# Expert results stored by slot and gathered by the recurrence, with joint transposes and rounding in both expert loops

**Profile.** How to read it: one execution, slowest core, us unless ns; L and a number is a source line. 1 busy time by engine, 2 the same in 40 slices (tenths; PEclk the granted TensorE clock), 3 DMA queues, 4 the chain that set the end, 5 groups by cost and what they waited for, 6 DMA issues and landing times. The chain is left out here.

```text
span 1300.1 us, 36135 instructions
## 1 busy us (share of the span) xinstructions
PE 1116.3 (86%) x14378; PEld 826.7 (64%) x14378; DVE 850.4 (65%) x1837; ACT 609.8 (47%) x1297; POOL 598.2 (46%) x604
## 2 busy tenths in 40 slices
PE   6999999873999997879998989889886748999960
PEld 4778787653888886545555555555555537888860
DVE  4677776677455554676978778697763584555537
ACT  4666666352333331254665737465552523333324
POOL 4556565222577774506245151524411215777750
PEclk9999999996999998999999999999997969999995
DMA  8342320059433333100110101010000493333338
GB/s 302 127 155 77 121 83 34 2 201 333 162 103 105 103 104 98 34 33 4 34 35 3 34 4 34 3 34 3 3 2 3 158 331 127 105 102 102 106 114 347
DMA packets 50687, 125.54 MB, mean 97 GB/s; under 512 B 7648, under 2 KB 26848, under 8 KB 47712
## 3 DMA queue, kind: packets, MB, share of 16 engines
q1 hardware_dynamic: 36896, 86.00, 18.5%
q0 software_dynamic: 13632, 37.24, 9.0%
HBM read 79.44 MB, written 43.78 MB: 95 GB/s over the span
## 5 line engine op out<-in xcount | busy, mean ns | idle before, releaser
L1152 POOL DMA_INDIRECT ffn_xs<-xn_rows,ffn_from_row x142 | 138.2, 973 | 108.7 <-DVE ffn_second_y_at L1568 66.0
L1160 POOL DMA_INDIRECT y_rows<-ffn_ys,ffn_to_row x142 | 139.9, 985 | 71.9 <-DVE ffn_ys L1614 37.1
L1596 DVE TENSOR_TENSOR ffn_act_in<-ffn_silu_g,ffn_ps_h 128x256 f32<-128x256 f32 x142 | 59.7, 420 | 158.0 <-ACT ffn_silu_g L1209 158.0
L1327 PE MATMUL ffn_ps_h<-ffn_w_high,ffn_xst 128*128 x568 | 159.9, 404 | 0.6 <-issue 0.6
L1209 ACT ACTIVATE ffn_silu_g<-ffn_ps_h 128x256 f32<-128x256 f32 x142 | 54.4, 383 | 221.9 <-PE ffn_ps_h L1327 221.9
L1348 PE MATMUL ffn_ps_o<-ffn_w,ffn_act_t 128*128 x852 | 134.5, 294 | 0.0
L1348 PEld LDWEIGHTS ffn_ps_o<-ffn_w,ffn_act_t 128*128 128x128 f32 x852 | 109.9, 189 | 0.3 <-issue 0.2
L1327 PEld LDWEIGHTS ffn_ps_h<-ffn_w_high,ffn_xst 128*128 128x128 f32 x568 | 98.5, 192 | 13.8 <-issue 1.1
L1933 POOL TENSOR_TENSOR rec_mixed_k<-rec_mixed_k,rec_xnt 128x512 f32<-128x512 f32 x16 | 17.4, 1088 | 194.3 <-DVE rec_mixed_k L2739 194.3
L725 DVE TENSOR_TENSOR ret_probs<-ret_score,ret_causal 128x2048 f32<-128x2048 f32 x32 | 73.3, 2291 | 31.1 <-PE ret_score L572 31.1
L1327 PE MATMUL ffn_ps_h<-ffn_w_low,ffn_xst 128*128 x284 | 90.0, 399 | 0.0
(11 more groups left out here) (365 smaller groups left out, 2869.9 us busy)
## 6 DMA issues: line engine op xcount, KB each, us to landing
home<-y_rows SPq DMA_DIRECT2D x30, 512.0 KB, 4.8
w_split<-home SPq DMA_DIRECT2D x24, 512.0 KB, 3.7
ffn_w_high<-w_split SPq DMA_DIRECT2D x8, 1024.0 KB, 8.8
ffn_w_low<-w_split SPq DMA_DIRECT2D x8, 1024.0 KB, 10.9
ffn_w<-w_split SPq DMA_DIRECT2D x8, 1024.0 KB, 13.2
home<-in_f_w SPq DMA_DIRECT2D x12, 512.0 KB, 5.8
xn_rows<-home SPq DMA_DIRECT2D x12, 512.0 KB, 10.8
out<-x SPq DMA_DIRECT2D x8, 512.0 KB, 5.7
```

What stands on the lines that cost most here:

```text
L1152: pool.indirect_dma_start(xs[:, n % SLOTS, :], None, xn_rows[:], bass.IndirectOffsetOnAxis(ap=from_row[:, n:n + 1], axis=0)) \
L1160: pool.indirect_dma_start(y_rows[:], bass.IndirectOffsetOnAxis(ap=to_row[:, m:m + 1], axis=0), ys[:, m % SLOTS, :], None).then_inc(ys_stor ...
L1327: mm = pe.matmul(ps_h[:, u % 2, :], one_pass(xst[:, n % 3, part, k, :]), one_pass(w1[w_part][k][:, bass.ds(e, E_COLUMNS)]), start=(part + ...
L1596: dve.tensor_tensor(act_in[:, n % 3, :], silu_g[:, u % 2, :], ps_h[:, u % 2, FF:2 * FF], ALU.mult) \
```

**Timings so far.**

| what | value |
|---|---|
| median of 3 runs | 1299.8 us (1298.83 to 1303.99) |
| the profiled execution's own time | 1301.92 us |
| its span in the profile | 1300.1 us |
| mean granted TensorE clock | 0.943 of full speed |
| busy share PE / DVE / ACT / POOL | 86% / 65% / 47% / 46% |
| first expert layer's loop | about 315 to 508 us |
| recurrence | about 515 to 1025 us |
| second expert layer's loop | about 1070 to 1258 us |
| plain loads of result rows (home<-y_rows) | 4.8 us from issue to landing, median of 30 |
| scatter of a tile of results | 142, 985 ns each on GpSimd, 2.4 us from issue to landing |

**Computes.**

```python
x = L0_attn_a_x
x = x + _L0_attn_a_ref(_layernorm(x, axis=-1), ...)      # retention
x = x + _L0_ffn_ref(_layernorm(x, axis=-1), Wg, bg, w1, w2)
x = x + _L0_attn_b_ref(_layernorm(x, axis=-1), ...)      # RWKV-6 recurrence
x = x + _L0_ffn_ref(_layernorm(x, axis=-1), Wg, bg, w1, w2)

def _moe(x, Wg, bg, w1, w2):      # E = 8 experts, K = 2 per token, DIM = 256, DFF = 512
    t = x.reshape(-1, D)
    logits = t @ Wg.T + bg
    probs = jax.nn.softmax(logits, axis=-1)
    topw, topi = jax.lax.top_k(probs, K)
    topw = topw / jnp.sum(topw, axis=-1, keepdims=True)
    combine = jnp.sum(jax.nn.one_hot(topi, E, dtype=t.dtype) * topw[..., None], axis=1)
    def body(acc, packed):
        w1e, w2e, ce = packed
        h = t @ w1e.T
        gate, up = jnp.split(h, 2, axis=-1)
        a = jax.nn.silu(gate) * up
        o = a @ w2e.T
        return (acc + ce[:, None] * o, None)
    out, _ = jax.lax.scan(body, jnp.zeros_like(t), (w1, w2, combine.T))
    return out.reshape(B, S, D)
```

**Change tried.** In the first expert layer the output tiles are stored by SyncE as they are, in slot order, with plain DMAs, and GpSimd's scatters go. The recurrence gathers its rows by the slot of each choice: per chunk eight indirect DMAs of 128 rows on GpSimd, in place of two plain loads by SyncE. For the first chunk four gathers stand at the end of the expert layer's block and four at the start of the recurrence's, and three constant fills of GpSimd move behind the second chunk's first gathers. In both expert layers the transposes of activations (of tile n - 2) and of tokens (of tile n + 3) in one step go into one PSUM bank, and are rounded by one ScalarE and one VectorE operation. The freed banks give the hidden products four banks in place of two. The second expert layer keeps its scatters.

```diff
-        xst = sb("xst", [P, 3, 2, KT, P])
+        moved = sb("moved", [P, 3, 2, 2, KT, P])
...
-        act_t = sb("act_t", [P, 3, 2, KT, P])
...
-        ps_l = ps("ps_l", [P, BANK])
-        ps_h = ps("ps_h", [P, 2, BANK])
-        ps_a = ps("ps_a", [P, BANK])
+        ps_h = ps("ps_h", [P, H_BANKS, BANK])
         ps_o = ps("ps_o", [P, 2, BANK])
-        ps_xt = [ps_t, ps_h]
+        ps_xt = [ps_t[:], ps_h[:, 0:KT, :]]
+        ps_a, ps_l = ps_h[:, KT, :], ps_h[:, KT + 1, :]
...
+        def moves_of(n):
+
+            return slice(0 if 0 <= n + X_AHEAD < NTILES else 1, 2 if 0 <= n - ACT_LAG < NTILES else 1)
+
+        def moved_in_bank(n):
+            return ps_t[:, n % 2, :].rearrange("p (m k t) -> p m k t", m=2, k=KT)[:, moves_of(n)]
+
+        def moves_through(n):
+
+            return n + X_AHEAD + 1
...
+                    for n in range(NTILES):
+                        sp.wait_ge(ys_ready, n + 1)
+                        sp.dma_start(y_rows[n * P:(n + 1) * P, :], ys[:, n % SLOTS, :]).then_inc(ys_stored[n % SLOTS], 16)
...
-                if out is None:
-                    for h in range(2):
-                        for s, tile in enumerate(returned_rows(home)):
-                            sp.dma_start(tile[:, 2 * h:2 * h + 2, :],
-                                         y_rows[s * TOKENS:(s + 1) * TOKENS, :].rearrange("(p i) c -> p i c", p=P)[:, 2 * h:2 * h + 2, :]) \
-                                .then_inc(first_rows[h], 16)
...
-                for n in range(NTILES + SCATTER_LAG):
+                for n in range(NTILES + (SCATTER_LAG if out is not None else 0)):
                     if n < NTILES:
                         if n >= SLOTS:
-                            pool.wait_ge(xst_in_psum, n - SLOTS + 1)
+                            pool.wait_ge(moved_in_psum, moves_through(n - SLOTS - X_AHEAD))
                         pool.indirect_dma_start(xs[:, n % SLOTS, :], None, xn_rows[:],
                                                 bass.IndirectOffsetOnAxis(ap=from_row[:, n:n + 1], axis=0)) \
                             .then_inc(xs_loaded[n % SLOTS], 16)
                     m = n - SCATTER_LAG
-                    if m == 0:
+                    if m == 0 and out is not None:
                         pool.wait_ge(route_step, TO_ROW)
-                    if m >= 0:
+                    if m >= 0 and out is not None:
                         pool.wait_ge(ys_ready, m + 1)
                         pool.indirect_dma_start(y_rows[:], bass.IndirectOffsetOnAxis(ap=to_row[:, m:m + 1], axis=0),
                                                 ys[:, m % SLOTS, :], None).then_inc(ys_stored[m % SLOTS], 16)
+                if out is None:
+
+                    for u in range(SLOTS):
+                        pool.wait_ge(ys_stored[u], 16 * len(range(u, NTILES, SLOTS)))
+                    for s, tile in enumerate(returned_rows(home)):
+                        for i in range(2):
+                            pool.indirect_dma_start(tile[:, i, :], None, y_rows[:], slot_of_choice(place_i, s, i)) \
+                                .then_inc(first_rows[0], 16)
...
-                def act_high(n):
-                    act.wait_ge(act_t_in_psum, n + 1)
-                    act.activation(one_pass(act_t[:, n % 3, 0]), act_t_in_bank[n % 2], ACT.Copy).then_inc(act_t_high, 1)
-
-                def x_high(n):
-                    act.wait_ge(xst_in_psum, n + 1)
-                    act.activation(one_pass(xst[:, n % 3, 0]), xt_in_bank(n), ACT.Copy).then_inc(xst_high, 1)
+                    if n >= 2:
+                        act.wait_ge(act_ready, n - 1)
+                    act.activation(silu_g[:, u % 2, :], ps_h[:, n % H_BANKS, 0:FF], ACT.Silu).then_inc(silu_ready, 1)
+
+                def move_high(n):
+                    act.wait_ge(moved_in_psum, moves_through(n))
+                    act.activation(one_pass(moved[:, n % 3, 0, moves_of(n)]), moved_in_bank(n), ACT.Copy).then_inc(moved_high, 1)
...
-                def transpose_x(n):
-                    pe.wait_ge(xs_loaded[n % SLOTS], (n // SLOTS + 1) * 16)
-                    if n >= 2:
-                        pe.wait_ge(xst_ready, n - 1)
-                    for k in range(KT):
-                        mm = pe.transpose(ps_t[:, n % 2, k * P:(k + 1) * P], xs[:, n % SLOTS, k * P:(k + 1) * P], ident[:])
-                    mm.then_inc(xst_in_psum, 1)
-
-
-
-                def hidden(n, u, e):
-
-                    pe.wait_ge(xst_ready, n + 1)
-                    if n >= 2:
-                        pe.wait_ge(act_ready, n - 1)
+                def move(n):
+                    x_tile, act_tile = n + X_AHEAD, n - ACT_LAG
+                    if n + X_AHEAD >= 2:
+                        pe.wait_ge(moved_ready, moves_through(n - 2))
+                    if act_tile >= 0:
+                        pe.wait_ge(act_ready, act_tile + 1)
+                        for k in range(KT):
+                            mm = pe.transpose(ps_t[:, n % 2, C + k * P:C + (k + 1) * P], act_in[:, act_tile % 3, k * P:(k + 1) * P], ident[:])
+                    if x_tile < NTILES:
+                        pe.wait_ge(xs_loaded[x_tile % SLOTS], (x_tile // SLOTS + 1) * 16)
+                        for k in range(KT):
+                            mm = pe.transpose(ps_t[:, n % 2, k * P:(k + 1) * P], xs[:, x_tile % SLOTS, k * P:(k + 1) * P], ident[:])
+                    mm.then_inc(moved_in_psum, 1)
+
+                def hidden(n, e):
+
+                    pe.wait_ge(moved_ready, moves_through(n - X_AHEAD))
+                    if n >= H_BANKS:
+                        pe.wait_ge(act_ready, n - H_BANKS + 1)
                     for part, w_part in ((0, 0), (1, 0), (0, 1)):
                         for k in range(KT):
-                            mm = pe.matmul(ps_h[:, u % 2, :], one_pass(xst[:, n % 3, part, k, :]),
+                            mm = pe.matmul(ps_h[:, n % H_BANKS, :], one_pass(moved[:, (n - X_AHEAD) % 3, part, 0, k, :]),
                                            one_pass(w1[w_part][k][:, bass.ds(e, E_COLUMNS)]),
                                            start=(part + w_part + k == 0), stop=(w_part == 1 and k == KT - 1))
                     mm.then_inc(h_in_psum, 1)
...
-                def transpose_act(n):
-                    pe.wait_ge(act_ready, n + 1)
-                    if n >= 2:
-                        pe.wait_ge(act_t_ready, n - 1)
-                    for k in range(KT):
-                        mm = pe.transpose(act_t_in_bank[n % 2][:, k, :], act_in[:, n % 3, k * P:(k + 1) * P], ident[:])
-                    mm.then_inc(act_t_in_psum, 1)
-
                 def output(n, u, e):
-                    pe.wait_ge(act_t_ready, n + 1)
+                    pe.wait_ge(moved_ready, moves_through(n + ACT_LAG))
...
-                            transpose_act(n - ACT_LAG)
-                        if n + X_AHEAD < NTILES:
-                            transpose_x(n + X_AHEAD)
+                        move(n)
                         if n == LAG:
                             pe.wait_ge(w2_loaded, 16 * len(second_loads))
                         if n >= LAG:
                             output(n - LAG, (n - LAG) % UNROLL, offset[n - LAG])
                         if n + 1 < NTILES:
                             offset[n + 1] = expert(packed, BEHIND + n % UNROLL + 1)
-                            hidden(n + 1, (n + 1) % UNROLL, offset[n + 1])
+                            hidden(n + 1, offset[n + 1])
...
-                def act_low(n):
-                    dve.wait_ge(act_t_high, n + 1)
-                    dve.tensor_tensor(one_pass(act_t[:, n % 3, 1]), act_t_in_bank[n % 2], act_t[:, n % 3, 0], ALU.subtract) \
-                        .then_inc(act_t_ready, 1)
-
-                def x_low(n):
-                    dve.wait_ge(xst_high, n + 1)
-                    dve.tensor_tensor(one_pass(xst[:, n % 3, 1]), xt_in_bank(n), xst[:, n % 3, 0], ALU.subtract) \
-                        .then_inc(xst_ready, 1)
+                def move_low(n):
+                    dve.wait_ge(moved_high, moves_through(n))
+                    dve.tensor_tensor(one_pass(moved[:, n % 3, 1, moves_of(n)]), moved_in_bank(n), moved[:, n % 3, 0, moves_of(n)],
+                                      ALU.subtract).then_inc(moved_ready, 1)
...
+def slot_of_choice(place_i, s, i):
+    column = s * TILES + i
+    return bass.IndirectOffsetOnAxis(ap=place_i[:, column:column + 1].bitcast(mybir.dt.uint32), axis=0)
...
-                for c in range(1, CHUNKS):
-
-                    sp.wait_ge(xt_in_psum, c)
-                    sp.wait_ge(ys_added, c * 2 * CT)
-                    for s, tile in enumerate((xn, second_y)):
-                        sp.dma_start(tile, y_rows[s * TOKENS:(s + 1) * TOKENS, :].rearrange("(p i) c -> p i c", p=P)
-                                     [:, c * CT:(c + 1) * CT, :]).then_inc(ys_loaded, 16)
-                sp.wait_ge(ys_loaded, (CHUNKS - 1) * 32)
```

(122 more changed lines are left out.)

8 lines of the change are left out of this document (1 added, 7 removed).

**Predicted.** The prediction took TensorE to bound both expert loops and VectorE to have hardly an idle moment in later recurrence chunks. It summed 1300 - 2 + 3.3 + 3.5 + 11 = 1315 us, 8 times in 10 between 1299 and 1326.

**Effect.** The edit cost 2.3% of the run time.

| | before | changed |
|---|---|---|
| median | 1301.0 us (1298.83 to 1303.99, 8 runs) | 1331.1 us (1327.49 to 1336.89, 8 runs) |
| span of the profiled execution | 1300.1 us | 1328.2 us |

The ratio is 1.023 (95% interval 1.0209 to 1.0252): slower, by about 30 us.

The account below looks back on a forecast made before the run.

Parts of the forecast that it names:

- the three places of the loss: Start of the recurrence +3.3 us, chunk 1's second-choice rows +3.5 us, first-choice rows of the later chunks +11 us.
- The expert loops gain nothing beyond about 2 us: Both expert loops: TensorE-bound, so the shared bank and joint rounding give only about 2 us, for dropped waits and fuller ramps.
- The boundary between the expert layer and the recurrence costs 3.3 us: First loop to recurrence: the second half's four gathers land near 522.8 instead of being there at 519.47, +3.3 us.
- Chunk 1's second-choice rows come 8 us late, later idleness hides 5, and 3.5 are left: Recurrence, chunk 1: rows gathered behind GpSimd's last addition land about 8 us late; VectorE's later idleness hides some 5, +3.5 us.
- In each later chunk four gathers land 1.8 us later than a plain load, six times, 11 us: Recurrence, later chunks: first-choice gathers land after 6.6 us against 4.8, on a VectorE with hardly an idle moment, +11 us.
- GpSimd's issue time falls into its idle stretches: Recurrence: the extra time GpSimd spends issuing gathers falls where it was idle, so no term was added.

**Why the prediction was wrong.**

The forecast was slower by 1.2%, 1315 us with a range of 1299 to 1326. The kernel took 1331.1 us, slower by 2.3% (1.0209 to 1.0252), outside the range. The direction was right, and so were the three places of the loss; a fourth, TensorE's clock, was left out, and the price of the gathers was put at 18 us and was about 30. (The terms of the forecast add up to 1315.8 us.)

In the profiles the parts are these: 9.8 us at the boundary between the expert layer and the recurrence, where 3.3 were forecast; 2.6 us of slower TensorE work, where none was; 6.4 us for chunk 1's second-choice rows (every token has two result rows, one for each choice), where 3.5 were; and 14.8 us for the first-choice rows of chunks 2 to 7, where 11 were. That is 33.6 us, less 5.5 us won elsewhere, 4.6 of them by the first loop, which ended sooner; the spans differ by 28.1.

**The main cause.** The recurrence's rows come by 64 indirect gathers that GpSimd issues one after another, where two plain loads brought a chunk's rows, and they reach VectorE late at points where its next work is these rows. With plain loads in all places (in slot order, so that the gathering is left out), and everything else of the change kept, the kernel took 0.9999 (0.9981 to 1.0017) of the time before. With such loads for chunks 1 to 7 only, it took 1.0077 (1.005 to 1.0104). So of the loss of 2.3% about 1.5% (20 us) belongs to the gathers of chunks 1 to 7 and about 0.8% (10 us) to those of the first chunk and the block's end between them.

**The expert loops gain nothing beyond about 2 us: held.** The joint transposes and rounding alone gave 1.0007 (0.999 to 1.0024). TensorE was busy for all of the first loop from 360 to 500 us, before and after. In the profiles the changed kernel's first loop ended 4.6 us earlier, but variants with the same loop code ended it between 503.3 and 506.2 us, against 507.9 before, so only part of the 4.6 us can be the code's.

**The boundary between the expert layer and the recurrence costs 3.3 us: this step failed, it cost 9.8 us.** The sum took the landing of the rows as the only condition. The second half of the first chunk's rows was added 11.6 us after the start of the last output copy before, and 21.4 us after it in the changed kernel. What it had wrong is the block's end, the point that all engines must reach before the next part of the program starts. The second four gathers stand behind it, and it did not come when GpSimd had issued its last DMA, but when GpSimd's drain, its sequencer's last operation in the block, was over: 13.9 us after the last output copy's start, against 7.1 before. The drain ended 6.2 us after the last gather instruction (511.0 to 517.2), while the first half's rows lay there unused from 512.9. Before, the drain ended at 514.9, together with SyncE's issue of the plain loads, so no row of the engines' work showed it. Moving the gathers behind the block did not help (1.0228), since the drain took 5.9 us even without them and eight gathers then stood in a row; letting GpSimd reach its drain early, on top of that, ended the block 3.7 us sooner and gave 1.0186. With the drain out of the way the second half was still added 17.3 us after the last copy's start, 5.7 us more than before, as eight gathers have to be issued and landed there; with plain loads it was added after 11.9 us.

**Left out: TensorE's slower clock, about 2.6 us in the profile.** From the addition of the second half to ScalarE's first hidden product took 16.6 us (524.75 to 541.38), against 14.0 before (519.47 to 533.50). The 2.6 us lie in TensorE's fill transposes and first projection, which ended 6.5 us after VectorE's input was ready, against 3.9 before. The same 22 transposes, before and then changed:

```profile
526.91 2.62 PE L2525 MATMUL rec_odd<-ident 128*128 128x128 f32 x22 [1.18 <-ACT rec_xnt L2021]
```

```profile
532.20 4.95 PE L2529 MATMUL rec_odd<-ident 128*128 128x128 f32 x22 [1.18 <-ACT rec_xnt L2025]
```

The stretch from 530 to 540 us had a granted clock of 1.00 before, the upper of the two levels (2.4 GHz) throughout, and in the changed kernel 0.66, so much of it ran at the lower one (1.2 GHz). It was not the 14.2 us of idleness at the block's end that did this directly: from 515 to 520 us the clock was 0.50 in both kernels, and from 525 to 530 us it was back at 1.00 in both. It fell after that stretch, in which TensorE, waiting for the late second half, was busy for 1.98 us, where before it had been busy for 3.68. By stretch (PE, PEld, DVE, ACT, POOL, PEclk, DMA, GB/s), before and then changed:

```profile
525.00:530.00 5.00, 3.68 (x27) 2.89 (x27) 2.64 (x3) 2.65 (x4) 2.30 (x3) 1.00 0.63 206
530.00:540.00 10.00, 9.46 (x56) 4.92 (x55) 4.57 (x9) 1.07 (x2) 3.33 (x4) 1.00 0.01 4
```

```profile
525.00:530.00 5.00, 1.98 (x17) 1.62 (x15) 4.22 (x16) 0.68 (x3) 1.21 (x2) 1.00 0.00 0
530.00:540.00 10.00, 8.67 (x32) 6.31 (x33) 3.86 (x7) 2.94 (x5) 7.77 (x8) 0.66 0.20 55
```

The size is that of one profile: in the kernel that only adds the first-choice rows later, and starts the recurrence in the same way, the same work took 15.4 us. Nor is it shown that the gathers alone are to blame: with plain loads in all places it took 15.3 us, also with a stretch at the lower level (526 to 528 us at 0.50).

**Chunk 1's second-choice rows come 8 us late, later idleness hides 5, and 3.5 are left: the lateness held, the hiding failed.** VectorE waited 6.09 us for them. The wait carried on to VectorE's next products for 5.5 us: the idleness ahead of them, which was to hide it, was a wait for what follows from the same addition, and it stayed as long (3.88 us before, 3.90 changed). A wait of 2.73 us for the next chunk's rows followed. From ScalarE's first hidden product to the first scan the kernel lost 9.3 us in all (67.1 us against 57.8). In the kernel that only adds the first-choice rows later, without that second wait, 6.4 of the 9.3 us stayed; with plain loads for chunks 1 to 7 none did (57.5 us).

**In each later chunk four gathers land 1.8 us later than a plain load, six times, 11 us: right mechanism, a low price.** The wait was 2.7 us each time. In the chunk that was looked at, GpSimd's first gather took 1.53 us and another 1.04, not 0.97, while VectorE was at work beside it, and the issue began 2.98 us after VectorE's first product of the chunk, not 2.74: the fourth gather landed 7.2 us after the first was issued, not 6.6. Six waits of 2.7 are 16 us. One lies ahead of the first scan and cost 2.9; five lie between the first and the last scan, and those seven chunks grew by 11.9 us (395.2 to 407.1). That the lateness and not the issuing was the price is shown by the kernel that keeps every gather and only adds the first-choice rows later in VectorE's order: the six waits went, the seven chunks took 396.4 us and the kernel 1.0132 of the time before, about 13 us less than the changed one.

**GpSimd's issue time falls into its idle stretches: held.** After the eight gathers of a steady chunk GpSimd still sat idle for 13.2 us before its next addition (26.08 before the change), and with the additions moved later the seven chunks took only 1.2 us more than before.

The Trainium skill, in "DMA: Bandwidth & Descriptors", section "Anatomy of one DMA — SWDGE (gpsimd) path", gives a DMA from GpSimd a fixed part of about 2.0 us that is mostly the confirmation of the write, plus its bytes at 436 GB/s; worked out from that page, 128 KB should take an estimated 2.3 us. For the scatters the traces agree (2.4 us); the gathers landed in 2.8 to 2.9 us, half a us above it. The slot stores, which are issued by SyncE and not on that path, landed in 1.8.

The same skill, in "SBUF — State Buffer", section "SBUF: two separate sides", says that GpSimd shares one pair of SBUF ports with VectorE, that whichever holds the pair shuts the other out for a whole instruction, and that a VectorE operation in a 2-port mode so keeps GpSimd from writing the descriptors of a DMA. This trace shows gathers of 0.95 us while VectorE was quiet and up to 2.23 us beside its float32 products, but also one of 0.94 us beside its additions; which kind of VectorE operation stretches a gather was not tried, so that the ports are the reason is not shown.

What stays open: why the drain ended 6.2 us behind the last gather and 3.6 us behind the last scatter, and took 5.9 us with nothing issued for 30 us before it. The runs show when it starts and ends and that it can be hidden, not what it waits for.

**What to carry to other kernels.**

Before a load is replaced by gathers from GpSimd, find the instruction that uses its rows and ask how long ahead the load could start: if it had been landing just in time, nearly every us of the slower path is lost. Moving the use is then a cheap cure: 12.7 of the 30 us came back by moving one addition. Work that is taken from an engine that is not the limit gives nothing: the joint rounding took one operation per step from two engines, and the time stayed at 1.0007. And a block's end is a cost of its own: look for the last engine's drain in the sequencers' rows, and let GpSimd reach its drain early rather than give it a last wait or a last DMA.

**What the runs showed of the hardware.**

- GpSimd's drain at the end of a block took 5.9 to 9.8 us in every profile, in the changed kernel and in the one before, also when no indirect DMA had been issued for 30 us (5.9 us) and when it was reached in mid-loop (7.0 us). SyncE's took 0.007 us, TensorE's weight sequencer's 0.64 us and ScalarE's up to 1.7 us.
- An indirect gather of 128 rows of 1 KB took GpSimd 0.95 us with 0.30 us between two, and up to 2.23 us beside VectorE's work; it landed 2.7 to 4.1 us after its issue. A plain store of 128 KB from SyncE landed in 1.8 us.
- TensorE's granted clock was 0.50 from 515 to 520 us, after idleness of 7.4 us before the change and 14.2 us after it, and 1.00 from 525 to 530 us in both. In the changed kernel, where TensorE was busy for only 1.98 us of that last stretch, it then fell to a mean of 0.66 from 530 to 540 us; before, with 3.68 us busy, it stayed at 1.00. The same 22 transposes took 4.95 us in place of 2.62.
